# A two-layer gated block: the first half's linear queries stacked by TensorE and ScalarE in place of DMAs, the last normalisations shared, the last relu in two blocks

## The diff under test

For the first half, constant selection matrices `SEL` (built once on GpSimd) multiply the high and the low part of `QS` into the PSUM banks S2 and S3 in the stacked order, and ScalarE copies these into `Qst`. The second half keeps its three DMAs. Of the last layer's normalisations VectorE does the first sequence of each half and ScalarE the second. The last 256 relu rows of the second half go to two banks of 256 columns, each with its own relu. The first half's last product (`mlp_third`) has its first part ahead of `mlp_first(1)`, in another bank. The order on every engine is changed around these.

```diff
+        SEL = sb("SEL", [128, 2, QUADS, 128 // ROWS, ROWS], F16)
+        OUT = [(M1, 0), (P1, HW)]
+        LAST = (S3, S0)
...
 # sync: the first half's query DMAs are gone
-            for h in range(HALVES):
-                sp.wait_ge(S["q1_hi"], h + 1)
-                stack(Qst, 0, QS, HIGH, hcols(h), f"q1_stacked{h}")
...
+            sp.wait_ge(S["q1_hi"], HALVES)
+            stack(Qst, 0, QS, HIGH, hcols(1), "q1_stacked1")
...
 # scalar
+            def queries1_placed(n):
+                act.wait_ge(S["q1_turned"], n + 1)
+                A.copy(Qst[:, 2 * n:2 * n + 2, hcols(0)], AB[n][:, :].rearrange("r (q t) -> r q t", q=2)).then_inc(S["ab_free"], 1)
...
+            def last_high(n):
+                act.wait_ge(S["l1_ps"], 2 * HALVES + n)
+                A.activation(u1h[:, 1, 2 + n, :], LAST[n][:, 0:HW], ACT.Relu).then_inc(S["u1_hi"], 1)
...
             queries1_exp(0)
             queries1_high(0)
+            queries1_placed(0)
+            queries1_placed(1)
+            normalise(2, 1)
             linear_scores(0, 0)
             linear_scores(0, 1)
-            normalise(2, 1)
             linear_scores(1, 0)
             turned(2, 1, M0)
+            mlp_first_weights()
             linear_scores(1, 1)
             queries1_exp(1)
-            mlp_first_weights()
             queries1_high(1)
...
 # gpsimd
+            def selections():
+                pool.wait_ge(S["triangles_ready"], 1)
+                step(g.memset(SEL[:, :, :, :, :], 0.0))
+                for row, part in ((0, HIGH), (1, LOW), (2, HIGH)):
+                    last = g.tensor_copy(SEL[:, part, :, :, row], idf[:, :].rearrange("p (a q) -> p q a", q=QUADS))
+                last.then_inc(S["select_ready"], 1)
...
+            selections()
             diagonals(0, 0, 0)
+            diagonals(0, 0, 1)
             inverse_deviation(1, 1)
...
             diagonals(1, 0, 0)
+            inverse_deviation(2, 0)
             diagonals(1, 0, 1)
             diagonals(1, 1, 0)
-            inverse_deviation(2, 0)
             diagonals(1, 1, 1)
+            residual1(0)
...
 # vector
+            def normalise_first(layer, h):
+                dve.wait_ge(S["ln_rstd"], 2 * layer + h + 1)
+                b = HB * h
+                v.tensor_scalar(xn[:, b, :], X[:, b, :], mv[:, b, 0:1], rstd[:, b:b + 1], ALU.subtract, ALU.mult).then_inc(S["shared"], 1)
...
             queries1_min(0)
-            mix(1, 6, 9)
+            mix(1, 8, 9)
             queries1_phi(0)
+            queries1_low(0)
             mix(1, 9, 10)
-            queries1_low(0)
             mixed(1)
...
             reciprocals(0)
+            reciprocals(1)
             linear_scores(1, 0)
-            reciprocals(1)
             queries1_min(1)
+            queries1_phi(1)
             linear_scores(1, 1)
-            queries1_phi(1)
             queries1_low(1)
...
             linear_scores(2, 0)
+            normalise_first(3, 0)
             linear_scores(2, 1)
+            reciprocals(3)
             linear_scores(3, 0)
-            reciprocals(3)
...
 # tensor
+            def queries1_turned(part):
+                pe.wait_ge(S["q1_lo" if part else "q1_hi"], 1)
...
+                for n in range(2):
+                    for q in (2 * n, 2 * n + 1):
+                        last = mm(AB[n][:, (q % 2) * HW:(q % 2) * HW + HW], SEL[:, part, q, :, :].rearrange("p a r -> p (a r)"), QS[:, part, hcols(0)],
+                                  start=part == HIGH and q % 2 == 0, stop=part == LOW and q % 2 == 1)
+                    if part == LOW:
+                        last.then_inc(S["q1_turned"], 1)
...
+                if (h, part) == (1, 1):
+                    pe.wait_ge(S["u0_lo"], 2 * HALVES)
+                    for n in range(2):
+                        f = 2 * part + n
+                        for k in range(FC):
+                            for u in (u0h, u0l):
+                                last = mm(LAST[n][:, 0:HW], w1[:, k, f * 128:(f + 1) * 128], u[:, h, k, :],
+                                          start=u is u0h and k == 0, stop=u is u0l and k == FC - 1)
+                        last.then_inc(S["l1_ps"], 1)
+                    return
...
             folded(1, 2, 1)
+            keep_clock(2)
+            queries1_turned(HIGH)
+            queries1_turned(LOW)
             linear_scores(0, 0)
             linear_scores(0, 1)
-            keep_clock(6)
+            keep_clock(4)
             linear_scores(1, 0)
             linear_scores(1, 1)
             transposes(2, 1, M0)
             linear_queries(1)
             weigh_keys(0)
             weigh_keys(1)
-            keep_clock(4)
+            keep_clock(5)
...
             linear_scores(3, 0)
+            transposes(3, 0, M0)
             linear_scores(3, 1)
-            transposes(3, 0, M0)
...
             transposes(3, 1, M0)
+            mlp_third(0)
             mlp_first(1)
-            mlp_third(0)
+            mlp_third(0, 1)
             mlp_second(1, 0)
             mlp_second(1, 1)
             mlp_third(1)
```

More of the change, by code:

```diff
@@ L45 @@
 SCALED = ((1, 1), (2, 1), (3, 0), (3, 1))
+SHARED = ((3, 0), (3, 1))
 SCALE1 = 32.0
@@ L161, in build @@
             "triangles_ready clear_v clear_k ones_ready pads_ready casts_ready rank_ready "
-            "k_ps k_hi k_lo k_stacked0 k_stacked1 q_stacked0 q_stacked1 v_stacked q1_stacked0 q1_stacked1 v_ps v_ready ln_var ln_rstd ln_mean ln_shift normed scaled xT_ps xT_ready q_ready_w q_ps q_hi q_lo "
+            "k_ps k_hi k_lo k_stacked0 k_stacked1 q_stacked0 q_stacked1 v_stacked q1_stacked1 v_ps v_ready ln_var ln_rstd ln_mean ln_shift normed scaled shared xT_ps xT_ready q_ready_w q_ps q_hi q_lo "
             "bo_ps bv_rep bo_ready wo_ready tanh_done xb_ready "
@@ L166, in build @@
             "x2_full x1_ready x2_hi x2_lo hid_ps hid_ready log_ps log_shift log_exp gates_ready gT_ps gT_ready bias_ps "
-            "we_high we_low mixv_ps mixa_ps diagonals x2_ready xb1_ready rest_ready mlp_f sign_doubled w0_differences w0_ready w1_ready w2_ready "
+            "we_high we_low mixv_ps mixa_ps diagonals select_ready q1_turned q1_placed x2_ready xb1_ready rest_ready mlp_f sign_doubled w0_differences w0_ready w1_ready w2_ready "
             "q1_ps q1_min q1_exp q1_phi q1_hi q1_lo den_ready linv_ps lina_ps lin_masked "
@@ L175, in build @@
         LINV = MIXV + sum(VQUADS) * HB
-        LINA = MAXES + sum(SQUADS) * HB
+        STACKA = MAXES + sum(SQUADS) * HB
+        LINA = STACKA + 2
         LIN = NB * QUADS // 2
@@ L219, in _ @@
             sp.dma_start(kbits[:, :], a["kbits"]).then_inc(S["kbits_in"], 16)
-            for h in range(HALVES):
-                sp.wait_ge(S["q1_hi"], h + 1)
-                stack(Qst, 0, QS, HIGH, hcols(h), f"q1_stacked{h}")
-                sp.wait_ge(S["q1_lo"], h + 1)
-                stack(Qst, 1, QS, LOW, hcols(h), f"q1_stacked{h}")
+            sp.wait_ge(S["q1_hi"], HALVES)
+            stack(Qst, 0, QS, HIGH, hcols(1), "q1_stacked1")
+            sp.wait_ge(S["q1_lo"], HALVES)
+            stack(Qst, 1, QS, LOW, hcols(1), "q1_stacked1")
             for h in range(HALVES):
@@ L268, in normalise @@
                 act.wait_ge(S["ln_shift"], SCALED.index((layer, h)) + 1)
-                for b in seqs(h):
+                for b in seqs(h)[int((layer, h) in SHARED):]:
                     last = A.activation(xn[:, b, :], X[:, b, :], ACT.Identity, bias=shift[:, b:b + 1], scale=rstd[:, b:b + 1])
@@ L362, in queries1_high @@
                 A.activation(QS[:, HIGH, hcols(h)], phiQ[:, hcols(h)], ACT.Copy, scale=SCALE1).then_inc(S["q1_hi"], 1)
+                if h == 0:
+                    return
                 act.wait_ge(S["q1_hi"], h + 1)
-                act.dma_start(Qst[2:128:ROWS, :, hcols(h)], QS[:, HIGH, hcols(h)]).then_inc(S[f"q1_stacked{h}"], 16)
+                act.dma_start(Qst[2:128:ROWS, :, hcols(h)], QS[:, HIGH, hcols(h)]).then_inc(S["q1_stacked1"], 16)
+            def queries1_placed(n):
+                act.wait_ge(S["q1_turned"], n + 1)
+                A.copy(Qst[:, 2 * n:2 * n + 2, hcols(0)], AB[n][:, :].rearrange("r (q t) -> r q t", q=2)).then_inc(S["ab_free"], 1)
             def mlp_first_weights():
@@ L436, in _ @@
             normalise(1, 1)
-            products_kept(0, 1, 1)
             mixture_input(1)
@@ L440, in _ @@
             load_table(ACT.Exp, 4)
+            products_kept(0, 1, 1)
             products_kept(1, 0, 0)
@@ L446, in _ @@
             products_kept(1, 1, 1)
+            gates_turned(1)
             keys1_placed()
-            gates_turned(1)
             products_kept(1, 2, 0)
+            turned(2, 0, M0)
             products_kept(1, 2, 1)
-            turned(2, 0, M0)
             queries1_exp(0)
             queries1_high(0)
+            queries1_placed(0)
+            queries1_placed(1)
+            normalise(2, 1)
             linear_scores(0, 0)
             linear_scores(0, 1)
-            normalise(2, 1)
             linear_scores(1, 0)
```

(100 more changed lines are left out.)

## What the kernel has to compute

```python
# x, ctx: (32, 128, 128); layernorm has no weights
x = x + tanh(g_xattn[0]) * mha(layernorm(x), ctx, ctx)        # 16 heads of 8, causal softmax
x = x + tanh(g_ffn[0])   * moe(layernorm(x))                  # 20 experts of 128x128, the best 2 kept
x = x + tanh(g_xattn[1]) * linear_attn(layernorm(x), ctx, ctx)
x = x + tanh(g_ffn[1])   * sign_mlp(layernorm(x))             # 128 -> 512 -> 512 -> 128

# linear_attn, per head, causal:
Q, K = elu(q @ Wq + bq) + 1, elu(k @ Wk + bk) + 1;  V = v @ Wv + bv
Si += K (x) V;  Zi += K;  out = (Q . Si) / (Q * Zi + 1e-6);  then @ Wo + bo

# sign_mlp: weights are +1 or -1, by bits
h = concat([x, -x]); h = 2*relu(s0 * h @ w0); h = 2*relu(s1 * h @ w1); h = s2 * h @ w2
```

## Baseline

| what | value |
|---|---|
| time, median of 3 runs | 101.76 us (100.21 to 102.28) |
| profiled execution | 101.02 us; span of its slowest core 99.3 us |
| spans of the 8 cores | 97.7 to 99.3 us, core 0 the longest |
| mean granted TensorE clock | 0.98 on core 0, 0.993 to 1.0 on the others |
| busy share on core 0 | TensorE 90%, VectorE 75%, ScalarE 55%, GpSimd 46% |
| chain that ended last, by engine | TensorE 60%, VectorE 14%, DMA 10%, GpSimd 5%, ScalarE 4% |

### Profiler output for the unedited kernel

How to read it: one execution, slowest core, us unless ns; L and a number is a source line. 1 busy time by engine, 2 the same in 40 slices (tenths; PEclk the granted TensorE clock), 3 DMA queues, 4 the chain that set the end, 5 groups by cost and what they waited for, 6 DMA issues and landing times.

```text
span 99.3 us, 2732 instructions; the slowest of 8 cores (97.7 to 99.3 us)
## 1 busy us (share of the span) xinstructions
PE 89.8 (90%) x1053; PEld 57.5 (58%) x1053; DVE 74.8 (75%) x214; ACT 54.3 (55%) x111; POOL 45.6 (46%) x106
## 2 busy tenths in 40 slices
PE   3999999999999989999999999938899889979960
PEld 1356554456767775448376458934364466957840
DVE  5438289769997999999998999657679986548431
ACT  0554632566687998965735961106567864174220
POOL 7969706553669830075000970599346670200000
PEclk9999999999999999999999999997599999999999
DMA  0998412451233415000000000030003000000101
GB/s 30 205 259 225 139 50 59 74 167 20 92 86 83 160 61 182 3 0 7 0 0 0 0 0 0 2 81 0 7 0 86 0 0 0 7 0 0 53 0 53
DMA packets 5480, 5.43 MB, mean 55 GB/s; under 512 B 668, under 2 KB 4508, under 8 KB 5468
## 3 DMA queue, kind: packets, MB, share of 16 engines
q1 hardware_dynamic: 4364, 4.07, 14.8%
q10 hardware_dynamic: 1104, 1.20, 4.7%
HBM read 3.43 MB, written 0.26 MB: 37 GB/s over the span
## 4 chain that ended last, share of the span: by engine, by line
PE 60%; DVE 14%; DMA 10%; POOL 5%; ACT 4%; issue 3%; SPq 1%; POOLq 0%
DMA WA<-in_wa 7%; PE P L1106 6%; PE M L1184 4%; PE S L1251 4%; DVE X L805 3%; DMA Qst<-QS 3%; PE P L1220 3%; PE P L1177 3%; PE P L1189 2%; DVE xn L668 2%; PE S L1084 2%; PE S L1052 2%; PE S L1134 2%; PE M L996 2%; POOL rstd L498 2%
## 5 line engine op out<-in xcount | busy, mean ns | idle before, releaser
L557 POOL TENSOR_SCALAR_AFFINE_SELECT DG<-gates 128x512 f32<-128x512 f32 x10 | 6.1, 635 | 15.5 <-DVE gates L783 15.5
L538 POOL TENSOR_SCALAR_AFFINE_SELECT EX<-EX 128x512 f32<-128x512 f32 x16 | 10.2, 663 | 5.9 <-ACT EX L322 5.9
L716 DVE TENSOR_REDUCE negmax<-S 128x4 f16<-128x512 f32 x15 | 9.7, 693 | 2.0 <-PE S L1057 1.9
L322 ACT ACTIVATE EX<-S 128x512 f32<-128x512 f32 x16 | 8.7, 594 | 3.7 <-PE S L1084 3.6
L1189 PE MATMUL P<-still 128*128 128x512 bf16 x26 | 9.2, 472 | 1.5 <-DVE still L872 1.5
L1177 PE MATMUL P<-MIX,DG 128*128 128x128 f32 x80 | 9.9, 278 | 0.0
L1177 PEld LDWEIGHTS P<-MIX,DG 128*128 128x128 f32 x80 | 9.5, 192 | 0.7 <-issue 0.3
L805 DVE SCALAR_TENSOR_TENSOR X<-S,gates,X 128x128 f32<-128x128 f32 x28 | 8.8, 343 | 0.3
L498 POOL TENSOR_TENSOR rstd<-veps,halfneg 128x2 f32<-128x2 f32 x8 | 5.6, 702 | 6.7 <-DVE veps L661 6.6
L386 ACT COPY EX<-S 128x512 f32<-128x512 f32 x8 | 4.5, 586 | 6.0 <-PE S L1206 6.0
L354 ACT COPY MIX<-S 128x512 f32<-128x512 f32 x10 | 5.6, 576 | 2.9 <-PE S L1136 2.8
(11 more groups left out here) (226 smaller groups left out, 214.9 us busy)
## 6 DMA issues: line engine op xcount, KB each, us to landing
We<-in_We SPq DMA_DIRECT2D x5, 256.0 KB, 3.0
Qst<-QS SPq DMA_DIRECT2D x8, 64.0 KB, 1.9
kbits<-in_kbits SPq DMA_DIRECT2D x1, 448.0 KB, 3.3
WB<-in_wb ACTq DMA_DIRECT2D x1, 400.0 KB, 6.7
Kst<-KS SPq DMA_DIRECT2D x6, 64.0 KB, 2.3
Vst<-VS SPq DMA_DIRECT2D x3, 128.0 KB, 2.8
X<-in_x SPq DMA_DIRECT2D x2, 128.0 KB, 4.3
ctxT<-in_ctxT ACTq DMA_DIRECT2D x2, 128.0 KB, 3.8
```

What stands on the lines that cost most here:

```text
L322: A.activation(EX[n % (2 * PLACES)][:, :, :].rearrange("s q t -> s (q t)"), AB[i % 2][:, :], ACT.Exp)\
L538: g.affine_select(out=ex[:, :, :], in_=ex[:, :, :], compare_op=ALU.is_ge, fill=0.0, base=0, pattern=[[0, QUADS], [1, T]], channel_multipli ...
L716: vb.later(v.tensor_reduce(negmax[:, b % 2, :, i, MAXROW], maxima_bank(b, i)[:, :].rearrange("t (q s) -> t q s", q=QUADS), AX.X, ALU.max, ...
```

## A guess before measuring

The prediction took a chain across engines, in which TensorE waits, as the bound. Its terms, +0.4 + 0.9 - 0.45 - 0.65 - 0.3 - 0.4, summed to -0.5 us, giving 101.2 us with a range of 99.6 to 102.7.

## Measured

New time over old: 1.0213, so slower.

The changed kernel takes 103.25 us (median of 17 runs, 102.13 to 113.14), the kernel before 101.88 us in the 17 runs beside it (100.05 to 103.01). The ratio is 1.0213 with a 95% interval of 1.017 to 1.0255: slower, though the interval leaves open whether by more than 2%. Runs in the slower state, such as the one of 113.14 us in which two cores had a mean clock of about 0.82, stand in the medians and are left out of the ratio.

What follows compares the result with a forecast made beforehand.

Steps and rivals of the forecast that it cites:

- the shared normalisation: Last layer's normalisation split between two engines: about 0.45 us gained at its first use, little at its second.
- the building of the selection matrices: GpSimd's building of the constant selection matrices: the prediction's sum has no term for it.
- a better clock of the slowest core: Core 0, the slowest, may lose less to its low clock: 0.4 us gained.
- VectorE's order in the second half: Exponential (0.42) and query features (0.47) stand ahead of the second weighing of the keys: 0.9 us lost.
- The stacking: Before the first linear scores: fillers, selection matmuls and copies take about 2.6 us against 1.8 for the DMA, 0.8 lost.
- the new order of the products ahead: New order of diagonals, gates and products: folded products end some 0.4 us earlier, leaving 0.4 us of the stacking's loss.
- The end: Last stage: half-block relu and low part gain 0.65 us, half of the first output product in a wait about 0.3.
- Relu and low part on half a block: At the end, relu (0.61) and its low part (0.70) act on half a block: 0.65 us gained.
- half of the output product in a wait: Half of the first output product runs in the wait for the last input: about 0.3 us gained.
- The strongest way to the other side: Stacking late by the full 0.8 us, later weighing not regained, clock dropping on more cores during the copies: 102.8 us.

## Afterwards

### Why the prediction was wrong

The forecast was 101.2 us, a small gain. The kernel took 103.25 us against 101.88, ratio 1.0213 (1.017 to 1.0255). Main cause: two new orders on VectorE and GpSimd put about 2 us on the path of every core, which the half-block relu and the earlier MLP product (1.06 us) could not repay. GpSimd built the selection matrices beside a normalisation that TensorE waited for (0.89 us), and VectorE made query features ahead of the scores that TensorE waited for (1.12 us with one filler matmul). With both taken back, and four filler matmuls to keep the clock, the kernel took 100.1 us against 101.19, ratio 0.9928 (0.9881 to 0.9976), with the stacking by matmuls, the shared normalisation and the split relu all kept.

Three steps of the prediction failed: the building of the selection matrices, put at nothing, cost 0.89 us; the shared normalisation, put at 0.45 us of gain, did not start the MLP earlier; and the 0.4 us from a better clock of the slowest core did not come.

- **Building the selection matrices: a term that the sum did not have.** They were taken as built once and for nothing. GpSimd's memset (0.95 us) ran into VectorE's two normalising instructions at 35 us, which took 2.12 us instead of 1.23. TensorE has no wait over 0.16 us for 30 us from there, so 0.89 us stayed on the path. Built later, in GpSimd's idle time, they cost nothing there: 1.23 us again, and 29.57 us from there to the last folded product (the end of the experts), as in the changed kernel. The Trainium skill's page "SBUF — State Buffer" (Who interferes with whom) says that VectorE and GpSimd share a pair of ports, that a `tensor_scalar` on SBUF can take it in a two-port mode, and that the second to come is blocked until the first ends. On the blocking the trace agrees: the normalisation ended 0.08 us behind the memset. On who comes first it does not, and the measurement decides: on core 6 the second normalising instruction started at 35.70 us and the memset at 36.23, behind a mask of GpSimd that ended at 36.28, and yet the normalisation ended last.
- **VectorE's order in the second half: about right, the fillers behind it left out.** The prediction had the exponential and the features ahead of the second weighing of the keys, for 0.9 us. The new order put alone into the kernel before lengthened the stretch from the first linear scores to the residual (the first half's attention added to X) by 0.81 us, from 8.25 to 9.06. In the changed kernel it grew by 1.28 us (to 9.53), and with the old order and four fillers instead of five it was 8.41. The order is therefore shown in both directions. Part of the cost is that of fillers ahead of the output product, which outlast the wait that they were to fill: 0.42 us of the 1.12 in the changed kernel, 0.21 of the 0.81 in the kernel before.
- **The stacking: the loss about right, its terms less so.** The prediction set 2.6 us for fillers, selection matmuls and copies against a wait of 1.8 us for the DMA, 0.8 us lost. It took 2.25 us, as the two fillers took 0.43 us and not 0.82; the wait of the old kernel was 1.62 us from the medians and 1.41 core by core, so 0.63 or 0.84 was lost. It expected 0.4 us back from the new order of the products ahead; that stage gave 0.22. With the DMAs put back into the changed kernel the first linear scores start 1.37 us sooner, but the scores of the next sequence do not: ScalarE's new order, which copies the first scores only after a normalisation, holds them at 4.07 us after the last folded product either way. That order was not tested by itself.
- **The shared normalisation: the saving is there, and not on the path.** 0.45 us was to be gained. In the kernel with both orders taken back and four fillers, on the seven cores where the scores of sequence 2 come in time, the MLP's input is ready 0.34 to 0.49 us earlier after the residual than in the kernel before. But the MLP starts only 0.05 us earlier (4.36 to 4.37 us instead of 4.42), since TensorE has the scores and a weighing of sequence 2 ahead of it. In the changed kernel the stage even grew by 0.45 us (4.47 to 4.92), and that goes with those scores, which waited for their DMAs: on the two cores where they start at most 0.85 us after the residual the stage took 4.39 and 4.43 us, on the six others 4.73 to 4.96. VectorE's half then took 0.81 us beside GpSimd's masks instead of 0.35. That the late DMAs cause it was not tested by itself.
- **The end: the sum right, its terms not.** Relu and low part on half a block were to bring 0.65 us and brought 0.48 (0.39 and 0.44 us instead of 0.61 and 0.70), as half a block takes more than half the time. With half of the output product in a wait 0.95 us was expected; from the start of the MLP to the end it was 1.06 us (16.00 to 14.94), so the rest brought more than its 0.3. That the two made up for each other was luck.
- **The clock: not seen.** 0.4 us was taken off because the slowest core might keep its clock. In the profiled run all eight cores do, where before core 0 had 0.61 in one stretch, but the median core was 1.85 us longer (98.4 to 100.25). Over all runs nothing changed: a core is below 0.99 in 9 of the 17 runs of the changed kernel, and in 14 of the 26 of the kernel before whose cores are listed. The clock then turned into the price of each repair: with the two orders undone, six cores were as quick as in the kernel before or quicker, and two fell to the lower clock and took 99.5 and 99.9 us. Four fillers in the 0.95 us in which TensorE waits for ScalarE's copies kept the clock.
- **The strongest way to the other side** was named as stacking late by 0.8 us, the later weighing not regained and a lower clock on more cores, at 102.8 us. The first two came true and the third did not; the 0.89 us of the selection matrices, which it did not have, stood in its place, so that the near time is partly luck.

### What to carry to other kernels

Setting up a constant is not free because nobody waits for it: look at which instruction of another engine runs at that moment (here VectorE's normalisation beside GpSimd's memset), and whether anything waits for that one. When an order on one engine is changed, follow the consumer that waits for the instruction that was moved back, not the one that was moved forward. When a wait of TensorE changes its place, read the clock of every core afterwards, in several runs. Fillers that fit into a wait cost nothing here (2.25 us with and without them) and decided between 1.5% slower and 0.7% faster; fillers that outlasted their wait cost 0.42 us. And before an early start is counted as a gain, look at what the next instruction on the path waits for: scores that came 1.37 us sooner stood until ScalarE copied them.

### What the hardware showed that was not expected

- An instruction packet of 16 KB that meets the small query DMAs goes with a late landing, and its moment counts: 3.5 to 3.8 us where it starts 1.2 to 1.6 us after the first of them is issued (changed kernel), 2.5 to 3.2 us where it starts 0.2 to 0.8 us after it (scores masked first again), 2.1 to 2.2 us where none comes in the first 2.2 us (seven cores of the kernel before). It moved with edits that have nothing to do with these DMAs, such as VectorE's order; three more DMAs on the same queue did not change the landing. That the packet causes the delay was not tested by itself.
- The same kernel can lose TensorE's clock on two cores and keep it on six, with the same program and the same 0.95 us of waiting ahead. In four runs it was two cores each time, and not always the same two.
- The clock can outweigh the work: two kernels that differ by four filler matmuls alone took 102.03 and 100.1 us (ratios 1.0151 and 0.9928 to the kernel before), as the one without them had two cores at a mean clock of 0.966 in each of its four runs and the other none in ten.
